# One-hot rows of the author and tag counts: sixteen narrow comparisons with a per-partition scalar instead of two wide two-input ones

## The diff under test

Before, one VectorE instruction compares a constant row of numbers (`iota`) with the codes of all eight rows at once, both as tensors, so a step takes two wide instructions with two tensor inputs. After, each of the sixteen rows has an instruction of its own: `iota` is the only tensor input and the code comes as a scalar, one value for each partition. That scalar is f32, so a new small VectorE instruction per block (`codes`) converts the block's codes from bf16 to f32 into one of two buffers, and `code_ok` marks that it is done. ScalarE writes the bf16 codes `idT` once instead of in duplicate.

```diff
@@ -103,7 +103,8 @@
         A3s = sb("A3s", [P, 32])
         iota = sb("iota", [P, 2, P], BF16)
         ident = sb("ident", [P, P])
-        idT = sb("idT", [P, 2, 2 * B * 2, 2], BF16)
+        idT = sb("idT", [P, 2, 2 * B * 2], BF16)
+        code = sb("code", [P, 2, 2, 2 * VS * PB])
         hidx = sb("hidx", [P, 2, HC], U32)
         istage = sb("istage", [P, 2, 2, CH], U32)
         qT = sb("qT", [P, HALF])
@@ -230,6 +231,7 @@
         wb_ok = sem("wb_ok")
         att_ok = sem("att_ok")
         att_mv = sem("att_mv")
+        code_ok = sem("code_ok")
         oh_ok = sem("oh_ok")
         cn_ok = sem("cn_ok")
         cn_mv = sem("cn_mv")
@@ -717,11 +719,9 @@
                     n = N_SET + Q * t + q
                     act.wait_ge(setT, n + 1)
                     v0 = 2 * (B * t + P * q)
-                    for d in range(2):
-                        i = nc.scalar.activation(idT[0:LH, :, v0:v0 + 2 * P, d].rearrange("l c (v h) -> l c h v", h=2),
-                                                 ps[0:LH, (BWB, BPL)[n % 2], :].rearrange("l (c h v) -> l c h v", c=2, h=2),
-                                                 ACT.Copy)
-                    i.then_inc(idE, 1)
+                    nc.scalar.activation(idT[0:LH, :, v0:v0 + 2 * P].rearrange("l c (v h) -> l c h v", h=2),
+                                         ps[0:LH, (BWB, BPL)[n % 2], :].rearrange("l (c h v) -> l c h v", c=2, h=2),
+                                         ACT.Copy).then_inc(idE, 1)
 
             def transposed(b, g, u, reused):
 
@@ -970,17 +970,21 @@
                 v.scalar_tensor_tensor(out=wq[:, j % 2, :], in0=A1p[:, :], scalar=q, in1=A1hd[:, :],
                                        op0=ALU.mult, op1=ALU.add).then_inc(wq_ok, 1)
 
-            def onehots(s, j, free):
+            def onehots(j, u, free):
                 if free is not None:
                     dve.wait_ge(cn_ok, free)
                 for comp, (oh, n) in enumerate(((oh_lo, P), (oh_hi, NHI))):
-                    code = idT[0:LH, comp, 2 * VS * s:2 * VS * s + 2 * VS, :] if isinstance(s, int) else \
-                        idT[0:LH, comp, bass.ds(s * (2 * VS), 2 * VS), :]
-                    i = v.tensor_tensor(oh[0:LH, j % 2, :, :].rearrange("l v (m d) -> l v m d", d=2),
-                                        iota[0:LH, comp, 0:n].rearrange("l (m d) -> l m d", d=2).unsqueeze(1)
-                                        .to_broadcast([LH, 2 * VS, n // 2, 2]),
-                                        code.unsqueeze(2).to_broadcast([LH, 2 * VS, n // 2, 2]), ALU.is_equal)
+                    for w in range(2 * VS):
+                        i = v.tensor_scalar(oh[0:LH, j % 2, w, :], iota[0:LH, comp, 0:n],
+                                            code[0:LH, u, comp, 2 * VS * (j % PB) + w:2 * VS * (j % PB) + w + 1],
+                                            None, ALU.is_equal)
                 i.then_inc(oh_ok, 1)
+
+            def codes(b, u):
+
+                n = 2 * VS * PB
+                src = idT[0:LH, :, n * b:n * b + n] if isinstance(b, int) else idT[0:LH, :, bass.ds(n * b, n)]
+                v.tensor_scalar(code[0:LH, u, :, :], src, 1.0, None, ALU.mult).then_inc(code_ok, 1)
 
             def softmax_top(b):
 
@@ -1062,7 +1066,7 @@
                     start = first and j == 0
                     if not (last and j == PB - 1):
                         weights(s + 1, j + 1, None if start else 2 * s)
-                        onehots(s + 1, j + 1, None if start else s)
+                        onehots(j + 1, u if j < PB - 1 else 1 - u, None if start else s)
                     if first and j == 0:
                         dve.wait_ge(ids_ok, 1)
                         id_clamp(1)
@@ -1084,12 +1088,18 @@
                         place(b - 1)
                     if j == 13 and not nostage:
                         stage(b, u)
+                    if j == 11 and not last:
+                        codes(b + 1, 1 - u)
+                    if j == PB - 2 and not last:
+                        dve.wait_ge(code_ok, b + 2)
 
             weights(0, 0, None)
             residual(0)
             residual(1)
             lengths()
             dve.wait_ge(idE, Q)
+            codes(0, 0)
+            dve.wait_ge(code_ok, 1)
             onehots(0, 0, None)
             third_part(0)
             steps(0, 0, first=True)
```

## The computation

```python
hist_emb = item_emb[0][hist_ids]                     # (B, L, E), gathered
attn_in = concatenate([q, hist_emb, q - hist_emb, q * hist_emb], axis=-1)
score = _mlp3(attn_in, A1, a1, A2, a2, A3, a3)[..., 0]
# the author and tag histories: embeddings averaged over the valid positions
def _mean_pool(emb, maskf):
    m = maskf[..., None]
    return (emb * m).sum(1) / jnp.maximum(m.sum(1), 1e-06)
```

## Where the time went without the edit

| | before |
|---|---|
| time, median of 3 runs (lowest to highest) | 1250.22 us (1248.47 to 1251.55) |
| the profiled execution: its own time, its span | 1244.58 us, 1242.7 us |
| POOL busy | 919.0 us (74%), 882 instructions |
| PE busy | 1115.3 us (90%), 7370 matmuls |
| ACT busy | 748.7 us (60%) |
| DVE busy | 612.8 us (49%), 1741 instructions |
| DMA queue of the gathers | 74.0% of the 16 engines' span |
| chain of waits, share of the span | POOL 42%, PE 32%, issue 16%, DMA 6%, DVE 2% |

### One profiled run, no edit

The page is one execution under the profiler, slowest core; times in us unless marked ns, Lnnn a source line. Parts: engine busy times, 40 slices in busy tenths (PEclk is TensorE's granted clock), DMA queues, the critical chain, the costliest instruction groups (busy, mean ns, idle before and its releaser), DMA issues.

```text
span 1242.7 us, 24591 instructions
## 1 busy us (share of the span) xinstructions
PE 1115.3 (90%) x7370; PEld 719.8 (58%) x7370; DVE 612.8 (49%) x1741; ACT 748.7 (60%) x1814; POOL 919.0 (74%) x882
## 2 busy tenths in 40 slices
PE   2568999999997999969987899988998999999988
PEld 1344667656764566546755566655755666666543
DVE  6546564646463545535354363535455564654411
ACT  2587775767574665746555574666566675776111
POOL 6788777777777777777777777777777777777720
PEclk9978999999998999989989899998989899999999
DMA  8897358678888888888888888888888888873620
GB/s 136 57 78 95 26 27 27 27 29 28 27 27 27 27 26 27 27 27 27 26 27 27 27 27 26 27 28 27 27 27 27 28 26 27 26 68 27 120 11 1
DMA packets 51882, 44.32 MB, mean 36 GB/s; under 512 B 18929, under 2 KB 36434, under 8 KB 51730
## 3 DMA queue, kind: packets, MB, share of 16 engines
q0 software_dynamic: 28240, 29.94, 74.0%
q1 hardware_dynamic: 21418, 12.44, 3.7%
q10 hardware_dynamic: 2072, 0.10, 0.1%
HBM read 42.01 MB, written 0.00 MB: 34 GB/s over the span
## 4 chain that ended last, share of the span: by engine, by line
POOL 42%; PE 32%; issue 16%; DMA 6%; DVE 2%; ACT 1%; POOLq 0%; SPq 0%; ACTq 0%; DVEq 0%
POOL emb L366 36%; PE ps L510 10%; PE ps L474 7%; PE ps L486 5%; POOL parts L366 5%; DMA Sc<-srow 4%; PE ps L496 3%; PE ps L521 2%; PE ps L615 2%; DMA emb<-in_L_rec_item_emb,istage 1%; PE ps L461 1%; PE ps L533 1%; PE ps L656 1%; DMA parts<-in_r_hist_ids 0%; DMA parts<-in_L_rec_ctx_emb,cat_x 0%
## 5 line engine op out<-in xcount | busy, mean ns | idle before, releaser
L366 POOL DMA_INDIRECT emb<-in_L_rec_item_emb,istage x800 | 840.3, 1050 | 243.8 <-issue 242.0
L510 PE MATMUL ps<-h,A2s 128*128 128x400 f32 x1024 | 420.2, 534 | 0.0
L742 ACT ACTIVATE h<-ps,qbias 128x200 f32<-128x200 f32 x1024 | 353.3, 429 | 107.7 <-PE ps L474 89.8
L474 PE MATMUL ps<-embT,wq 64*128 64x200 f32 x2048 | 265.8, 370 | 69.6 <-ACT h L742 46.1
L763 ACT ACTIVATE h<-ps,vecT 128x400 f32<-128x400 f32 x256 | 152.3, 595 | 192.9 <-PE ps L510 192.9
L474 PEld LDWEIGHTS ps<-embT,wq 64*128 64x128 f32 x2048 | 179.4, 194 | 144.7 <-issue 92.3
L510 PEld LDWEIGHTS ps<-h,A2s 128*128 128x128 f32 x1024 | 189.3, 205 | 125.6 <-issue 55.2
L486 PE MATMUL ps<-oh_hi,oh_lo 100*128 100x98 bf16 x2048 | 228.2, 295 | 3.7 <-ACT cnt L752 2.3
L979 DVE TENSOR_TENSOR oh_lo<-iota,idT 100x1024 bf16<-100x1024 bf16 x256 | 175.6, 686 | 104.5 <-PE ps L486 97.8
L486 PEld LDWEIGHTS ps<-oh_hi,oh_lo 100*128 100x128 bf16 x2048 | 168.3, 133 | 68.7 <-issue 65.8
L1033 DVE CUSTOM_DVE_ANT_0 junk<-ps,embT 128x200 bf16<-128x200 f32 x256 | 83.5, 364 | 239.2 <-PE ps L533 239.2
(11 more groups left out here) (147 smaller groups left out, 500.5 us busy)
## 6 DMA issues: line engine op xcount, KB each, us to landing
emb<-in_L_rec_item_emb,istage POOLq DMA_INDIRECT x800, 7.2
embT<-in_L_rec_item_emb SPq DMA_DIRECT2D x12, 448.0 KB, 8.4
Sc<-srow SPq DMA_DIRECT2D x128, 3.1 KB
parts<-in_L_rec_D SPq DMA_DIRECT2D x1, 2048.0 KB, 9.9
parts<-in_L_rec_D POOLq DMA_DIRECT2D x1, 1280.0 KB, 9.8
embT<-in_L_rec_item_emb SPq DMA_DIRECT2D x2, 384.0 KB
parts<-in_L_rec_A SPq DMA_DIRECT2D x2, 256.0 KB, 4.6
mrow<-in_r_hist_mask SPq DMA_DIRECT2D x32, 12.5 KB
```

The lines of the kernel that those rows point to most:

```text
L366: pool.indirect_dma_start(out=dst, out_offset=None, in_=table, in_offset=bass.IndirectOffsetOnAxis(ap=idx, axis=0)).then_inc(done, 16)
L474: i = mm(ps[:, BZ1 + h, L * m:L * m + L], wq[E * h:E * h + E, j % 2, P * m:P * m + P], embT[E * h:E * h + E, u, L * j:L * j + L], start=Tr ...
L510: i = mm(z2, A2s[:, c, :], h1[:, (j - 1) % 2, c, :], start=(c == 0), stop=(c == HK - 1))
L742: i = nc.scalar.activation(h1[:, j % 2, m, L * h:L * h + L], ps[:, BZ1 + h, L * m:L * m + L], ACT.Relu, bias=bias)
```

## On the chip

Slower: a run takes 1.4% more time than it did.

| | before | after |
|---|---|---|
| time, median (lowest to highest) | 1250.11 us (1248.47 to 1251.55) | 1265.83 us (1262.46 to 1272.28) |
| the profiled execution: its own time, its span | 1244.58 us, 1242.7 us | 1263.10 us, 1261.3 us |
| DVE busy | 612.8 us, 1741 instructions | 987.8 us, 5341 instructions |
| POOL busy | 919.0 us | 862.2 us |

The kernel became slower: the ratio of after to before is 1.0135, 95% interval 1.0108 to 1.0162. The forecast was 1212 us.

The account below looks back on a forecast made before the run. It took GpSimd's gathers to bound the kernel: 56 us of blocking by wide comparisons becomes 15 us, a gain of 41 us, taken as 38 us after crowding, giving 1212 us, range 1190 to 1246 us.

Parts of the forecast that it names:

- gathers wait for VectorE's wide comparisons: GpSimd's gathers stand still until the VectorE instruction in progress ends; 56 of about 83 us lost over 800 gathers.
- that gathers gain 41 to 56 us and crowding gives back only a little: GpSimd gathers: 41 us gained, up to 56 if short comparisons don't block; crowded DMA queues and used-up slack leave 38 us.
- 0.10 us for one narrow comparison: VectorE one-hot rows: each of sixteen one-source comparisons estimated at 0.10 us, still blocking gathers for 15 us in all.
- the 1.6 us forecast: VectorE's work per step grows from 1.08 us to about 1.6 us, which its idle time takes.
- TensorE's 69.6 us of idle time as slack: TensorE has 69.6 us of slack before its first layer, which faster gathers use up, giving a little back.
- The other side that was named: Gathers wait for the whole 1.6 us burst of sixteen comparisons: 242 us lost, about 1435 us; slower outcome given 0.15.
- a small give-back: Faster gathers use up TensorE's slack and crowd the DMA queues; the gain taken falls from 41 to 38 us.

## Looking back

### Why the prediction was wrong

**The main cause.** The kernel is slower by 1.35% because its gathers, no longer held up by VectorE, are issued faster than the DMA engines can move them, and what else goes through those engines waits behind the backlog. In the first block the slices of the table that the counts are multiplied with land after 12.8 us instead of 8.4 us, and the end of block 1 comes 30.1 us later. With the same narrow comparisons but a wait on GpSimd that lets at most six gathers be under way, slices land after 4.1 us and the kernel takes 1242.6 us, 23 us less than after and 0.9943 of before [0.9925, 0.9962]; with at most ten they land after 10.0 us and it takes 1262.8 us. ScalarE's total wait for the slices moves with it, here before, after, with at most ten and with at most six (total us, times, longest):

```profile
ACT parts L707 <- DMA embT<-in_L_rec_item_emb: 17.0, 6, 6.5
```

```profile
ACT parts L709 <- DMA embT<-in_L_rec_item_emb: 45.8, 10, 8.8
```

```profile
ACT parts L715 <- DMA embT<-in_L_rec_item_emb: 34.5, 10, 6.4
```

```profile
ACT parts L715 <- DMA embT<-in_L_rec_item_emb: 8.7, 6, 2.4
```

**Right: gathers wait for VectorE's wide comparisons.** The prediction put this at 56 us. In the timeline of before, 215 gathers began inside a wide comparison and lost 31.1 us (low codes) plus 22.6 us (high codes) over their usual 0.946 us, 53.7 us in all. After, 479 began inside the narrow ones and lost 6.1 us. All 800 gathers together became 54.6 us shorter, so this part of the gain came. The Trainium skill, page "SBUF — State Buffer", section "SBUF: two separate sides", says that a VectorE instruction with two SBUF inputs shuts out a GpSimd operation that reads SBUF. This case agrees: a gather that met one took 1.43 us instead of 0.95 us.

**Wrong, the step that failed: that gathers gain 41 to 56 us and crowding gives back only a little.** The prediction took the shorter gathers for a shorter stream and set the give-back at 41 - 38 = 3 us, for which it gave no number. The gathers became shorter, but the last one started at 1104.5 us, no earlier than the 1098.8 us of before: there was little to win. The gathers' queue moved at most 24.1 KB per us before and 24.0 KB after, in ten stretches of 100 us each; 800 gathers of 32 KB need 25,600 / 24.0 = 1067 us at that rate, and from 15.9 to 1098.8 us they had taken 1083 us. So I estimate 16 us (25 us at 24.2 KB per us, the highest of any run), and not 41, as the most that a faster GpSimd could bring there. The trace of before told of it in its gathers' time from issue to landing, at 160 to 340 us and then at 500 to 1099 us:

```profile
emb<-in_L_rec_item_emb,istage POOLq DMA_INDIRECT x136, 4.6
```

```profile
emb<-in_L_rec_item_emb,istage POOLq DMA_INDIRECT x447, 8.8
```

The rate of issue is the same in both, one gather in 1.32 us (136 in 180 us) and one in 1.34 us (447 in 599 us). A landing time that grows from 4.6 to 8.8 us meanwhile is a queue that fills: the engines were already near their limit. The prediction looked at GpSimd alone, which at its gathers waited for other engines only 1.8 us in all, and took that for proof that it alone set the pace.

**Wrong in size: 0.10 us for one narrow comparison.** Eight take 1.31 us (128 wide) or 1.25 us (98 wide) from start to start, 0.16 us each, so a step's rows cost 2.56 us instead of the 1.6 us forecast. This error was not the cause of the loss. With a constant in place of the per-partition code eight comparisons took 0.87 us, and the kernel 1277.9 us; with half the rows left out in all blocks it took 1264.6 us. Both spare VectorE time, and neither is faster than after beyond its interval; and with at most six gathers under way the same sixteen comparisons come with 1242.6 us. VectorE's time is not free, though: it makes up 33% of the chain of waits after, 2% before.

**Wrong: TensorE's 69.6 us of idle time as slack.** The prediction let faster gathers use up the idle time before TensorE's first layer. Part of it is waiting that a backlog makes longer: it is 75.3 us after and 32.7 us with at most six gathers under way. After, GpSimd even waits 70.6 us for TensorE.

**The other side that was named did not happen.** The prediction's other case was that gathers wait for the whole burst of sixteen comparisons and the time rises to 1435 us. Gathers do find the gaps between narrow comparisons, as the 6.1 us above show, so that case is out. The slower outcome came by a way that the prediction had listed as a small give-back.

**What stays open.** With the first block's delay cut in other ways (wide comparisons in that block, or half the rows in all blocks) the loss came back later: the stretch from step 14 of block 2 to step 14 of block 3 took 92 to 95 us instead of 59.6 us. With half the rows ScalarE stood still in it for 35.39 us while gathers landed after 17.6 us. The traces point to waits for instructions, which come by DMA as well: ScalarE has 44 stalls of more than 2 us without a visible wait after the first 20 us of the ten traces, and 42 of them end 1.3 to 1.5 us after a transfer on the instruction queue q14 has ended. The longest was 17.5 to 35.4 us in the four runs that changed only the comparisons, 15.0 us with at most ten gathers under way and 8.0 us with at most six, but also only 7.3 us after and 8.7 us before. That those transfers waited behind the gathers I infer from this; no run isolates it. The Trainium skill, page "Runtime: NRT & Kernel Launch", section "Instruction fetch mechanics", says that a taken branch to a page that isn't loaded waits for a DMA fetch. The stalls lie where a turn of ScalarE's loop of two blocks begins, which would fit; that a branch sets the fetch off, no run here shows.

The kernel before was not run with at most six gathers under way, so it is not shown how much of the 0.9943 the bound alone would bring. With at most four, before took 1312.8 us and after 1281.8 us: there the narrow comparisons were worth 31 us. Nor is it separated how much of the 23 us came by TensorE's clock: from 40 to 160 us its mean granted clock (1.00 is the upper level of 2.4 GHz, 0.50 the lower of 1.2 GHz) was 0.80 after, 0.87 before and 0.93 with at most six, while TensorE was busy for 79.6, 95.9 and 104.6 us of the 120 us.

### What to carry to other kernels

Before freeing an engine that issues DMAs, look at the time from issue to landing over the run. Here it grew from 4.6 to 8.8 us at the same rate of issue, which told that the DMA engines were near their limit; faster issue then mostly lengthened the queue. An accidental brake can be what keeps short, urgent transfers quick; if it is taken away, put a bound on the transfers under way in its place. Here six were enough (the gathers' queue moved up to 24.1 KB per us, as in the kernel before), four starved the engines (up to 23.4), and ten were nearly as bad as no bound.

### What was not expected of the hardware

A narrow comparison with a per-partition f32 scalar costs 0.16 us from start to start, with a constant 0.11 us (0.87 us for eight). With the scalar it hardly held gathers up (6.1 us over 479 starts), although in the setup a one-source instruction on 128x800 made a gather take 1.31 us. The busy share of the DMA engines is no measure of their load: between 500 and 1099 us the kernel before moved 27 GB/s at a share of 0.88, and after with at most four gathers under way 26 GB/s at a share of 0.29.
